# The order of the first tiles after attention, an earlier reload of the last reciprocals, and one rounding moved from VectorE to ScalarE

## The diff under test

The high half of x1 for tiles 2 to 15 is made by ScalarE (`x1_high`), between the high half of h and the square; VectorE makes those of tiles 0 and 1 and all low halves (`x1_low`). In VectorE's step 1, `product` and `low_half` come first, then the layer norm, the reciprocals and the low half of x1; `normalize` comes last in steps 1 and 4. In SyncE's step 1 the turn of h comes ahead of the turn of x1 and the store of the reciprocals, and the broadcast load of the last reciprocals is issued in step 2 instead of step 3.

```diff
@@ SyncE
             def one(t, u):
-                if 3 <= t + 2 < NT:
+                if 4 <= t + 2 < NT:
                     turn_x1(t + 2)
-                if t == 1:
-                    store_reciprocals(B * KT - 1, B * KT)
                 if 0 <= t - 1 < BY_DMA:
                     for a in range(2):
                         turn_h(t - 1, a)
-                if t == 3:
+                if t == 1:
+                    turn_x1(3)
+                    store_reciprocals(B * KT - 1, B * KT)
+                if t == 2:
                     load_reciprocals(B * KT - 1, B * KT)
@@ ScalarE
+            def x1_high(t):
+                u, x1 = t % 2, resid[:, t, :]
+                act.wait_ge(x1_done, t + 1)
+                if t < 4:
+                    ge(act, x1T_ready, t - 1)
+                else:
+                    act.wait_ge(x1T_landed[u], 16 * ((t - 2) // 2))
+                act.activation(x1hl[u][:, 0], x1, ACT.Copy, scale=UP).then_inc(x1h_done, 1)
...
                     act.activation(hhl[nu][:, 0], hid[nu], ACT.Copy, scale=inv[:, nu:nu + 1]).then_inc(hh_done, 1)
+                if exists(t + 2, NT) and t > 0:
+                    x1_high(t + 2)
...
             take_silu(0)
+            x1_high(2)
             copy_out(PAIRS - 1, 1)
@@ VectorE
                 dve.tensor_scalar(x1, x1, mv1[:, u, 0:1], rs1[:, u:u + 1], ALU.subtract, ALU.mult).then_inc(x1_done, 1)
-                dve.wait_ge(x1_done, t + 1)
-                if t < 4:
-                    ge(dve, x1T_ready, t - 1)
-                else:
+
+            def x1_low(t):
+                u, x1 = t % 2, row(resid, t)
+                if t < 2:
+                    dve.wait_ge(x1_done, t + 1)
+                    dve.tensor_scalar(x1hl[u][:, 0], x1, UP, None, ALU.mult).then_inc(x1h_done, 1)
+                if t >= 4:
                     dve.wait_ge(x1T_landed[u], 16 * ((t - 2) // 2))
-                dve.tensor_scalar(x1hl[u][:, 0], x1, UP, None, ALU.mult).then_inc(x1h_done, 1)
                 dve.wait_ge(x1h_done, t + 1)
                 dve.scalar_tensor_tensor(out=x1hl[u][:, 1], in0=x1, scalar=UP, in1=x1hl[u][:, 0],
                                          op0=ALU.mult, op1=ALU.subtract).then_inc(x1l_done, 1)
...
-                    if t == 1:
-                        invert_sums(B * KT - 1)
-                    if exists(t + 2, NT):
+                    if t != 1 and exists(t + 2, NT):
                         layer_norm(t + 2)
-                    if exists(t + 4, NT):
-                        normalize(t + 4, u)
+                        if t != 4 and exists(t + 4, NT):
+                            normalize(t + 4, u)
+                        x1_low(t + 2)
                     if exists(t - 3, NT):
                         finish(t - 3)
                     product(t)
                     if exists(t - 1, NT):
                         low_half(t - 1)
+                    if t == 1:
+                        layer_norm(t + 2)
+                        invert_sums(B * KT - 1)
+                        x1_low(t + 2)
                     if exists(t + 3, NT):
                         residual(t + 3)
+                    if t in (1, 4):
+                        normalize(t + 4, u)
```

More of the change, by code:

```diff
@@ L1056, in step @@
                     layer_norm(0)
+                    x1_low(0)
                     residual(1)
@@ L1060, in step @@
                     layer_norm(1)
+                    x1_low(1)
                     copy_x1T(1, 1)
```

## The program it belongs to

```python
# attention layer
q, k = rope(x @ Wq + bq), rope(x @ Wk + bk)
v = x @ Wv + bv
p = softmax(q @ k.T / 4)               # per head, over 1024 keys
x = layernorm(x + (p @ v) @ Wo + bo)
# feed-forward layer; weights are rounded in bf16 to {-1, 0, 1} * scale per group of 64
gate, up = split(x @ ternary(w_gate_up).T)     # 1024 columns each
h = silu(gate) * up
h = h * rsqrt(mean(h * h) + eps)
x = layernorm(x + h @ ternary(w_proj).T)
```

## Baseline

| | before |
|---|---|
| time, median of 3 runs | 559.73 us (559.31 to 560.94) |
| profiled execution | 559.7 us, span 557.8 us |
| PE busy | 527.0 us (94%) |
| VectorE (DVE) busy | 473.1 us (85%) |
| ScalarE (ACT) busy | 390.4 us (70%) |
| GpSimd (POOL) busy | 206.2 us (37%) |

### Profiler output for the unedited kernel

How to read it: one execution, slowest core, us unless ns; L and a number is a source line. 1 busy time by engine, 2 the same in 40 slices (tenths; PEclk the granted TensorE clock), 3 DMA queues, 4 the chain that set the end, 5 groups by cost and what they waited for, 6 DMA issues and landing times.

```text
span 557.8 us, 8829 instructions
## 1 busy us (share of the span) xinstructions
PE 527.0 (94%) x2850; PEld 203.0 (36%) x2860; DVE 473.1 (85%) x857; ACT 390.4 (70%) x698; POOL 206.2 (37%) x406
## 2 busy tenths in 40 slices
PE   8975999999999999999999999999999989899994
PEld 3343522333332323323323333332234245466653
DVE  4998999998988989889898898998874368699986
ACT  6444646888788788887888878877778664354462
POOL 1666601243432534325333354230090123244333
PEclk9997999999999999999999999999999999899999
DMA  8969614302213022020330302300400036666673
GB/s 280 366 163 244 158 22 145 76 6 63 47 27 64 7 62 61 13 64 8 62 65 10 63 14 57 67 9 20 112 7 12 5 47 134 110 128 128 123 139 90
DMA packets 64942, 45.68 MB, mean 82 GB/s; under 512 B 44800, under 2 KB 58496, under 8 KB 64896
## 3 DMA queue, kind: packets, MB, share of 16 engines
q1 hardware_dynamic: 64896, 45.11, 35.2%
HBM read 24.45 MB, written 8.52 MB: 59 GB/s over the span
## 4 chain that ended last, share of the span: by engine, by line
PE 76%; DVE 14%; DMA 5%; issue 3%; SPq 1%; ACT 1%; POOL 0%; DVEq 0%; POOLq 0%; ACTq 0%
PE psum L551 23%; PE psum L537 22%; PE psum L522 19%; PE psum L638 4%; PE psum L508 2%; PE psum L621 2%; DMA probs<-probs 2%; DVE mx L875 2%; DVE resid L855 2%; DVE probs L855 2%; DVE stage L987 1%; DMA stage<-nmT 1%; DVE probs L995 1%; DMA early<-row_sums 1%; PE psum L599 1%
## 5 line engine op out<-in xcount | busy, mean ns | idle before, releaser
L875 DVE TENSOR_REDUCE mx<-psum 128x1 f32<-128x512 f32 x512 | 320.4, 684 | 36.1 <-PE psum L522 34.0
L807 ACT ACTIVATE probs<-psum 128x512 f32<-128x512 f32 x512 | 273.8, 597 | 75.3 <-PE psum L537 73.8
L522 PE MATMUL psum<-stage 96*128 96x512 bf16 x512 | 192.0, 382 | 7.3 <-DVE mx L875 3.4
L537 PE MATMUL psum<-stage 99*128 99x512 bf16 x512 | 192.4, 382 | 2.0 <-ACT probs L807 1.6
L551 PE MATMUL psum<-probs,vst 128*32 128x512 f32 x1024 | 140.5, 605 | 0.0
L537 PEld LDWEIGHTS psum<-stage 99*128 99x128 bf16 x512 | 49.4, 97 | 150.0 <-ACT probs L807 94.3
L522 PEld LDWEIGHTS psum<-stage 96*128 96x128 bf16 x512 | 49.6, 98 | 70.8 <-DVE mx L875 38.6
L638 PE MATMUL psum<-wT,stage 128*128 128x512 bf16 x246 | 58.5, 387 | 3.9 <-DVE stage L987 3.3
L800 ACT ACTIVATE stage<-stage 128x1024 bf16<-128x1024 f32 x16 | 16.9, 1057 | 41.1 <-DVE stage L987 41.0
L1137 POOL TENSOR_TENSOR tq<-tsign 128x512 bf16<-128x512 bf16 x12 | 13.9, 1156 | 73.3 <-ACT tsign L817 73.3
L638 PEld LDWEIGHTS psum<-wT,stage 128*128 128x128 f16 x256 | 24.9, 99 | 34.0 <-DVE stage L987 4.5
(11 more groups left out here) (88 smaller groups left out, 503.4 us busy)
## 6 DMA issues: line engine op xcount, KB each, us to landing
stage<-qk_parts SPq DMA_DIRECT2D x32, 192.0 KB, 3.8
stage<-qk_parts SPq DMA_DIRECT2D x32, 128.0 KB, 4.0
qk_parts<-part SPq DMA_DIRECT2D x8, 384.0 KB, 5.0
qk_parts<-wT SPq DMA_DIRECT2D x8, 384.0 KB, 4.7
early<-x_t SPq DMA_DIRECT2D x4, 512.0 KB, 7.8
attn<-w_gu SPq DMA_DIRECT2D x1, 2048.0 KB, 14.3
stage<-qk_parts SPq DMA_DIRECT2D x32, 64.0 KB, 4.1
resid<-x SPq DMA_DIRECT2D x2, 1024.0 KB, 6.8
```

The source lines that it names most:

```text
L522: pe.matmul(scores[turn_of(m)], qst[0:KROWS, kk, h, t * P:(t + 1) * P], kst[0:KROWS, kk, h, half * CH:(half + 1) * CH], start=True, stop=T ...
L537: pe.matmul(scoresT[bank_of(i, m)], kst[0:KROWS + MROWS, kk, h, key * P:(key + 1) * P], qst[0:KROWS + MROWS, kk, h, c * CH:(c + 1) * CH], ...
L807: act.activation(probs[:, m % 8, :], scoresT[bank_of(i, m)], ACT.Exp, scale=SCALE).then_inc(exp_done, 1)
L875: dve.tensor_reduce(mx[:, h, c // 2, c % 2:c % 2 + 1], scores[turn_of(m)], AX_X, ALU.max).then_inc(sc_used, 1)
```

## Expected

VectorE was taken to set the pace late in the loop, TensorE for a few steps after step 5. Terms of 4.2, 2 and 1.2 to 2 us were summed to 7.5 to 8.5, less 0.5: 551.8 us, range 549.0 to 555.5.

## Timing with the edit

Run time went down by 0.93%.

| | before | after |
|---|---|---|
| time, median of 4 runs each | 560.34 us (559.31 to 561.16) | 554.87 us (553.93 to 555.30) |
| ratio, 95% interval | | 0.9907 (0.9886 to 0.9929) |
| span of the profiled execution | 557.8 us | 552.1 us |
| VectorE busy | 473.1 us | 469.1 us |
| ScalarE busy | 390.4 us | 395.8 us |

What follows compares the result with a forecast made beforehand.

Steps and rivals of the forecast that it cites:

- the main cause: Step 4: earlier load of the last reciprocals and later division for tile 8 end VectorE's 5.21 us wait, about 4.2 us.
- The 1.64 us: Step 4, TensorE: the next eight matmuls take 3.54 us instead of about 1.9 at granted clock 0.84 to 0.87.
- The order of step 1: VectorE's step 1: with product and low half first, turned halves go out some 2 us sooner; counted about 2 us.
- the 2.10 us in front of the reciprocals: Step 1: VectorE waits 2.10 us for row sums while the inputs of its product are said to be there.
- The shorter step: Steps 4 to 12: VectorE falls to about 5.92 us, the step from 6.25 to 6.06; 1.2 to 2 us more.
- The deduction for sharing the DMA engines: Steps 4 and 5: the earlier load shares DMA engines with turns of x1 and h; about 0.5 us against.
- The strongest way to the other side: Every step: ScalarE's late x1 high half holds product back about 0.8 us, load delays turned halves; about 561.5 us; slower: 0.03.

## Review

### Why the prediction was right on the main cause, with the time inside its range, and too high on two of its terms

**The main cause.** Before, VectorE stood 5.21 us in step 4 in front of the attention division for tile 8, because the broadcast load of the last reciprocals, issued at 471.05 us, had not landed. TensorE idled 2.60 us behind it, and its next eight matmuls took 3.54 us instead of 1.90. Making this load a step sooner and this division last in its step removes the wait. With these two edits alone in the kernel before, the ratio to it is 0.9919 (0.9896 to 0.9943), about 4.5 us; with the two undone and the rest of the change kept, it is 0.9971 (0.9952 to 0.9990), 559.64 us against 561.32 us timed beside it. The full change has 0.9907 (0.9886 to 0.9929), about 5.2 us. The prediction put this term at 2.60 + 1.64 = 4.2 us, and that step was right.

**The clock's part.** The 1.64 us are the clock. The eight matmuls of 512 columns are 0.44 us apart (3.54 / 8) behind the idle time and 0.24 us apart (1.90 / 8) elsewhere, at a granted clock of 0.84 and 0.87 in the two windows around them, that is, partly at the lower level of 1.2 GHz. The changed kernel shows 1.00 in every window of 6 us from 446 to 542 us. The Trainium skill, TensorE: Matmul & The Clock Gate, "What's actually happening", says that the throttled state is the default and that activity releases it; the trace agrees, with 0.84 in the window that holds the 2.60 us of idling and 1.00 where they are gone.

**Two ways to the same end.** The prediction took the earlier load and the later division together. Each is enough by itself: with the division last and the load where it was, the division waits 1.12 us and the ratio is 0.9902 (0.9885 to 0.9919); with the load a step sooner and the division first in its step, 0.9888 (0.9857 to 0.9919). With neither it is 0.9971.

**The order of step 1 was counted at 2 us and brings at most about 1.** This is the step of the prediction that failed: with product and low half first in VectorE's step 1, the turned halves were to go out 2 us sooner, and all of that was to reach the end. TensorE did start tile 3 about 2 us sooner (461.25 us; before, 463.59 us with one matmul missing in the record). It did not keep the lead: ahead of tile 5 it waited 1.13 us for the turned halves of tile 2, and tile 5 began at 474.86 us, where its first half had begun at 475.50 us before. VectorE, too, had its product 1.69 us sooner at tile 1 and 0.18 us sooner at tile 2. On VectorE the wait was moved, not removed. The prediction read the 2.10 us in front of the reciprocals as time in which the inputs of the product are there. They were not: with the product put first, VectorE waits 2.02 us at the same place, for TensorE's matmuls of tile 1, and the product starts only 0.14 us after the point where the reciprocals had started (453.31 against 453.17 us). The 1.69 us are the other operations, which now come behind it in the same step. At the layer norm of tile 4 nothing is left of them: it starts at 459.44 us after waiting 0.96 us for GpSimd, where before it had started at 459.48 us after waiting 0.99 us. The chain of waits of the changed kernel between the products of tiles 1 and 2 (start, length, what):

```profile
456.41 1.14 ACT stage L813 x2
...
457.63 0.20 POOL veh L1204
457.90 0.55 POOL inv L1207
...
458.54 0.23 POOL ve L1188
458.84 0.58 POOL rs L1190
459.44 0.42 DVE resid L965
459.89 0.43 ACT stage L786
```

ScalarE's square (L813) stands behind the high half of x1, and GpSimd makes the inverse RMS norm first and the deviation for the layer norm of tile 4 second. But this queue is not what ate the lead: with the high half on VectorE the square starts at 454.47 us, GpSimd waits for VectorE's own statistics instead, and the product of tile 2 still comes at 460.63 us. With the old order of step 1 in the changed kernel the ratio is 0.9899 (0.9885 to 0.9914), no worse than 0.9907 (0.9886 to 0.9929), and from the two intervals a gain of 2 us can be excluded, one of 1 us can't. A smaller worth is open. In the one profiled execution of the old order, TensorE's late start of tile 3 makes VectorE wait 1.92 us for the high half on ScalarE, and the product of tile 12 comes 1.78 us later than in the changed kernel. Where the wait in step 4 stands, TensorE's 2 us are lost there: with the load and the division put back and the new order of step 1 kept, TensorE idled 4.81 us instead of 2.60.

**The shorter step was counted at 1.2 to 2 us, for the wrong reason.** VectorE was to fall from 6.25 to 5.92 us a step by giving up a rounding of 0.33 us. It fell to 6.11 us, and between the products of tiles 5 and 12 that is 42.85 us instead of 43.49, a gain of 0.64 us. Handing over the rounding bought almost nothing: VectorE's low half now waits 0.22 to 0.55 us for ScalarE, which can start only when the layer norm is done. With the rounding back on VectorE the step is 6.12 us and the ratio 0.9877 (0.9862 to 0.9892). What gives the 0.13 us a step is that the division now stands between the layer norm and the rounding that reads it: the rounding right behind it started 0.42 us after the layer norm had, the division, which doesn't read it, 0.30 us after (with the rounding on VectorE in both). Nor could a still shorter VectorE step have paid much: in the changed kernel TensorE runs without a gap from 475.03 to 493 us on the chain of waits, and starts a tile every 6.06 us up to 523.37 us.

**The deduction for sharing the DMA engines, 0.5 us, was right in kind.** The first turn of tile 2's halves, issued 3.1 us behind the broadcast load (467.93 against 464.84 us), took 5.1 us from issue to landing; with the load back in step 3 the same turn took 3.3 us, and the next one behind the load 4.7 us. Putting only the load back removes TensorE's 1.13 us there and adds waits of 0.82 and 0.77 us after it, with no difference in time that can be told. So the term's size stays open.

**In sum,** the terms were 4.2, 2, 1.2 to 2, and 0.5 against them. The first three add up to 7.4 to 8.2 us, and not to the 7.5 to 8.5 us of the prediction; its forecast of 551.8 us asks for 7.9 us from 559.73 us, more than the 6.9 to 7.7 us that the terms leave after the deduction. The runs show 4.5 us for the first alone, at most about 1 us for the second, and 0.64 us of trace for the third. The time, 554.87 us, lay within the range of 549.0 to 555.5 us near its slow end, because the largest term was right and the room for the others was wide. The strongest way to the other side, in which ScalarE's high half comes too late and holds the product back by 0.8 us a step, did occur in kind: in the steady steps its wait of 0.22 us or more ate nearly all of the 0.33 us that VectorE had been spared, and with the old order of step 1 it was 1.92 us in one step.

### What to carry to other kernels

Look for the one-off waits of the first and last steps before the steady step: a single load that lands late can cost the bottleneck engine its idle time and then the clock as well, here 2.60 us of idling and 1.64 us of slower matmuls in one place. Such a wait is removed by issuing the load sooner or by putting its reader later in the engine's order, and the second may need no other transfer to move. A start won by reordering is kept only if each later meeting point has room for it; and an operation handed to another engine pays only when its input is ready early enough to cover the way there and back.

### What the runs showed of the hardware

- On VectorE an operation that reads the result of the one ahead of it, behind a semaphore wait, started about 0.04 us after that one ended (kernel before: layer norm at 508.21 us for 0.38 us, rounding at 508.63 us). An independent one started about 0.09 us before that end (rounding back on VectorE, division in between: layer norm at 502.52 us for 0.39 us, division at 502.82 us). That is 0.12 us for this pair, and moving one independent operation in between gave 0.13 us a step. No run separates the wait from the reading itself. The Trainium skill, VectorE: DVE Perf Modes, "The DRAIN you can't avoid", says of eight copies in a row that a semaphore after each "costs nothing extra here"; the pair here, a reader right behind its producer, is another case, and for it the measured 0.12 us decides.
- Taking a rounding of 0.33 us off VectorE and onto ScalarE, where it takes 0.42 us, left VectorE's step shorter by 0.01 us. In the changed kernel ScalarE starts it 0.12 us after VectorE starts the division, and VectorE goes on 0.10 us after ScalarE ends (509.15 and 509.27 us; 509.69 and 509.79 us).
